# A spectral mixing kernel: the mask arrives transposed and in two planes, VectorE weights it in SBUF, and TensorE transposes the weighted mask back

## The edit

The mask is handed over transposed and with its real and imaginary parts as two planes. The squares, their sum, the logarithm and the maximum then work on it in that orientation without a transpose, and the PSUM copy QT is gone. DVE makes the transposed weighted mask from two tensors in SBUF, over all 384 rows it needs: Et holds 256 of its columns, Ex the remaining 128 for two of three chunks. PE transposes Et and Ex back into PSUM (RE_IM), and DVE copies that into En. The sum of prod over j moves from POOL to PE: four accumulating matmuls a tile into a PSUM bank (YS). `raw` has seven buffers where it had eight, wT three where it had four, squares are taken five tiles ahead where they were six, and Et is made two tiles ahead where it was one.

```diff
-RAW = 8
+RAW = 7
...
-AHEAD = 6
+AHEAD = 5
...
+def turned_planes(mask):
+
+    v = mask.view(np.float32).reshape(N, C, S, S, 2)
+    return np.ascontiguousarray(v.transpose(0, 1, 3, 4, 2)).reshape(N, C, S, 2 * S)
...
-        wT = sb("wT", P, 4, SCH, S)
+        wT = sb("wT", P, 3, SCH, S)
...
-        Et = sb("Et", P, TMJ + 1, 2, SCH, HALF)
+        Et = sb("Et", P, TMJ + 1, 2, SCH, MAIN)
+        Ex = sb("Ex", P, 2, 2, 2, S - MAIN)
...
-        prod = sb("prod", P, 2, HALF)
-        acc = sb("acc", P, 2, 2, HALF)
+        prod = sb("prod", P, 2, 2, HALF)
...
-        QT = ps("QT", P, SCH, 512)
-        WR = ps("WR", P, 3 * 512)
+        TMB = ps("TMB", P, 512)
+        YS = ps("YS", P, 512)
+        RE_IM = ps("RE_IM", P, 4 * 512)
...
+            for t in range(TILES):
+                if t % 2 == 1 and (t - 1) % (C * N) > 0:
+                    spread_z(t // N, t % N // 2)
+                if t + RAW < TILES:
+                    eng.wait_ge(Et_ready, past(t + 1))
+                    eng.wait_ge(Ex_ready, t + 1)
+                    load(t + RAW)
...
-                wait(eng, qT_ready, t - 1)
-                v = squares[:, :, :].rearrange("p m (t r) -> p m t r", r=2)
-                eng.tensor_tensor(qsum[:, j % 2, :, :], v[:, :, :, 0], v[:, :, :, 1], ALU.add).then_inc(qsum_ready, 1)
+                wait(eng, kmax_done, SCH * (t - 1))
+                eng.tensor_tensor(qsum[:, j % 2, :, :], squares[:, :, 0, :], squares[:, :, 1, :], ALU.add).then_inc(qsum_ready, 1)
...
-                eng.wait_ge(qT_ready, t + 1)
-                wait(eng, Et_ready, past(t - 3))
-                eng.activation(wT[:, j % 4, :, :], QT[:, :, 0:S], ACT.Ln, bias=tiny2[:, 0:1]).then_inc(ln_done, 1)
+                eng.wait_ge(qsum_ready, t + 1)
+                if t >= 3:
+                    eng.wait_ge(Et_ready, past(t - 2))
+                    eng.wait_ge(Ex_ready, t - 2)
+                eng.activation(wT[:, t % 3, :, :], qsum[:, j % 2, :, :], ACT.Ln, bias=tiny2[:, 0:1]).then_inc(ln_done, 1)
...
-            def sum_over_j(t, j, it, par):
-                eng.wait_ge(prod_ready, past(t + 1))
-                eng.wait_ge(acc_done, past(adds(it) + j - 1))
-                a = acc[:, par, :, :]
-                eng.tensor_tensor(a, a, prod[:, :, :], ALU.add).then_inc(acc_done, 1)
...
-            def transpose_squares(t, j):
-                eng.wait_ge(qsum_ready, t + 1)
-                for k in range(SCH):
-                    wait(eng, kmax_done, SCH * (t - 1) + k + 1)
+            def turn_mask(t, j):
+
+                eng.wait_ge(Et_ready, past(t + 1))
+                eng.wait_ge(Ex_ready, t + 1)
+                for ri in range(2):
+                    wait(eng, (En_re_ready, En_ready)[ri], t)
                     for m in range(SCH):
-                        last = turn(QT[:, k, m * P:(m + 1) * P], qsum[:, j % 2, m, k * P:(k + 1) * P])
-                last.then_inc(qT_ready, 1)
-
-            def transpose_weights(t, j):
-                eng.wait_ge(w_ready, t + 1)
-                if t % (C * N) == 2:
-                    eng.wait_ge(Et_ready, past(t))
-                wait(eng, Et_re_ready, re_done(t))
-                for m in range(SCH):
-                    for k, n in ((0, P), (1, REST)):
-                        a = WN0 + m * WIDE + k * P
-                        turn(WR[:, a:a + n], wT[0:n, j % 4, k, m * P:(m + 1) * P])
-
-            def transpose_raw(t, j, ri):
-                bank, at, stride = ((WR, RE0, HALF), (IS, 0, SLOT))[ri]
-                if ri == 1:
-                    wait(eng, Et_ready, past(t))
-                v = raw[:, j % RAW, :, :].rearrange("p m (t r) -> p m t r", r=2)
-                for k in range(SCH):
-                    for m, n in ((0, P), (1, REST)):
-                        a = at + k * stride + m * P
-                        last = turn(bank[:, a:a + n], v[0:n, m, k * P:(k + 1) * P, ri])
-                return last
+                        for k, n in ((0, P), (1, REST)):
+                            of = Et[0:n, ETSLOT[j % N], ri, k, m * P:(m + 1) * P] if m < 2 else Ex[0:n, t % 2, ri, k, :]
+                            a = 1024 * ri + m * SLOT + k * P
+                            last = turn(RE_IM[:, a:a + n], of)
+                    last.then_inc((re_psum, im_psum)[ri], 1)
+
+            def add_product(t):
+
+                eng.wait_ge(prod_ready, past(t + 1))
+                if t % N == 0:
+                    eng.matmul(YS[:, 0:2 * P], ident, zeros[:, :], start=True, stop=False)
+                for k, n in ((0, P), (1, REST)):
+                    for v, to in enumerate((ident, con("turned", ALLP))):
+                        last = eng.matmul(YS[0:n, k * P:(k + 1) * P], prod[:, t % 2, v, k * P:k * P + n], to,
+                                          start=False, stop=False)
+                if t % N == N - 1:
+                    last = eng.matmul(YS[:, 0:2 * P], ident, zeros[:, :], start=False, stop=True)
+                last.then_inc(acc_done, 1)
...
                 t = base + j
-                if it is not None:
-                    scratch(t, j, it, c, fetch)
-                    products_sm(t, j, c % 2)
-                    if c == 0 and j == 0:
-                        spread_first(it // C)
-                        return
-                    if j % 2 == 1 and not (last and j == N - 1):
-                        turn_z(t + 1, (j + 1) % N)
-                if j + 4 >= 0 and t + 4 < TILES:
-                    transpose_squares(t + 4, j + 4)
-                if j + 1 >= 0 and t + 1 < TILES:
-                    if it is not None:
-                        scratch_free(j, it, c, fetch)
-                        if j % 2 == 1 and not (last and j == N - 1):
-                            eng.wait_ge(z_copied, z_pair(it, j) + 1)
-                    transpose_raw(t + 1, j + 1, 1).then_inc(im_ready, 1)
-                if last and j == N - 1:
-                    wait(eng, Et_re_ready, re_done(min(t + 2, TILES)))
-                    eng.wait_ge(Et_ready, past(t + 1))
-                    products_tm_piece(j, 1, HALF - TMP).then_inc(tm_psum, 1)
+                first = c == 0 and j == 0
+                if not first and j + 1 >= 0 and t + 1 < TILES:
+                    turn_mask(t + 1, j + 1)
+                if it is None:
                     return
-                if j + 2 >= 0:
-                    if t + 2 < TILES:
-                        transpose_weights(t + 2, j + 2)
-                        transpose_raw(t + 2, j + 2, 0).then_inc(wr_ready, 1)
-                    if it is not None and j % TMJ == TMJ - 2:
-                        products_tm(t + 1, j + 1, it * TMH + j // TMJ).then_inc(tm_psum, 1)
-                    if it is not None and j % TMJ == TMJ - 1:
-                        products_tm_piece(j, 1, HALF - TMP).then_inc(tm_psum, 1)
+                scratch(t, j, it, c, fetch)
+                products_sm(t, j, c % 2)
+                if first:
+                    spread_first(it // C)
+                    return
+                if j % 2 == 1 and not (last and j == N - 1):
+                    turn_z(t + 1, (j + 1) % N)
+                if j % TMJ == TMJ - 2:
+                    products_tm(t + 1, j // TMJ, it * TMH + j // TMJ)
+                if j == 1 and c > 0:
+                    eng.wait_ge(u_ready, finished_within(it))
+                add_product(t - 1)
+                if j % TMJ == TMJ - 2:
+                    products_tm_piece(j // TMJ, 1, HALF - TMP).then_inc(tm_psum, 1)
...
-                    eng.tensor_tensor_reduce(expT[:, j % 2, k, :], QT[:, k, 0:S], wT[:, j % 4, k, :], 1.0, 0.0,
+                    eng.tensor_tensor_reduce(expT[:, j % 2, k, :], qsum[:, j % 2, k, :], wT[:, t % 3, k, :], 1.0, 0.0,
...
-            def mask_natural(t, j, pieces):
-                eng.wait_ge(wr_ready, t + 1)
-                if j % TMJ < 2:
-                    eng.wait_ge(tm_psum, past(pieces))
+            def mask_natural(t, j):
+                eng.wait_ge(re_psum, t + 1)
                 wait(eng, sm_psum, past(t - 1))
-                v = raw[:, j % RAW, :, :].rearrange("p m (t r) -> p m t r", r=2)
-                eng.scalar_tensor_tensor(En[:, j % 2, 0, :, :], v[:, :, 0:HALF, 0], TINY, WN, ALU.add, ALU.mult)
-                eng.tensor_tensor(En[:, j % 2, 1, :, :], v[:, :, 0:HALF, 1], WN, ALU.mult).then_inc(En_ready, 1)
-
-            def mask_transposed_re(t, j, made):
-                w = wT[:, j % 4, :, 0:HALF]
-                eng.scalar_tensor_tensor(Et[:, ETSLOT[j % N], 0, :, :], RE, TINY, w, ALU.add, ALU.mult).then_inc(made, 1)
-
-            def mask_transposed_im(t, j, made):
-                w = wT[:, j % 4, :, 0:HALF]
-                eng.wait_ge(im_ready, t + 1)
-                eng.tensor_tensor(Et[:, ETSLOT[j % N], 1, :, :], IM, w, ALU.mult).then_inc(made, 1)
+                eng.tensor_copy(En[:, j % 2, 0, :, :], RE).then_inc(En_re_ready, 1)
+                eng.wait_ge(im_psum, t + 1)
```

(175 more changed lines are left out.)

77 lines of the change are left out of this document (22 added, 55 removed).

## What the kernel has to compute

```python
def isoftmax(x, axis):
    soft = jax.nn.softmax(jnp.abs(x), axis=axis)
    return (soft * jnp.exp(1j * jnp.angle(x))).astype(x.dtype)

sig = jnp.fft.fft(x, n=S, axis=-1)
mask = isoftmax(knowledge_mask, axis=-2)
prod = sig[:, :, None] * jnp.conj(sig)[:, None]
corr = jnp.mean(jnp.fft.irfft(prod[..., :half], n=S, axis=-1), axis=-1)
sm = jnp.einsum('bics,jcst->bijct', sig, mask)
colA = sig[:, None] * sm
tm = jnp.einsum('bjct,jcst->bjcs', sig, mask)
colB = sig[:, :, None] * tm[:, None]
smearA = jnp.fft.irfft(colA[..., :half], n=S, axis=-1)
smearB = jnp.fft.irfft(colB[..., :half], n=S, axis=-1)
entangled = jnp.cos(pol) * smearA + jnp.sin(pol) * smearB
mix = jnp.exp(-0.5 * jnp.square((corr - mean_i) / std_i))[..., None]
y = jnp.sum(mix * entangled + (1.0 - mix) * x[:, :, None], axis=2) / N
```

## Where the time went without the edit

| | before |
|---|---|
| time, median of 3 runs | 2533.28 us (2529.72 to 2537.0) |
| profiled execution: time / span | 2522.91 us / 2521.1 us |
| PE busy | 2344.1 us (93%) |
| PEld busy | 2212.8 us (88%) |
| ACT busy | 2258.7 us (90%) |
| DVE busy | 2119.0 us (84%) |
| POOL busy | 2106.5 us (84%) |
| chain that ended last | PE 58%, ACT 17%, DVE 9%, issue 9%, DMA 4%, POOL 2% |
| read from HBM | 486.41 MB, 207 GB/s over the span |
| mean granted clock of PE | 0.987 of full speed |

### One profiled run, no edit

The page is one execution under the profiler, slowest core; times in us unless marked ns, Lnnn a source line. Parts: engine busy times, 40 slices in busy tenths (PEclk is TensorE's granted clock), DMA queues, the critical chain, the costliest instruction groups (busy, mean ns, idle before and its releaser), DMA issues.

```text
span 2521.1 us, 67542 instructions
## 1 busy us (share of the span) xinstructions
PE 2344.1 (93%) x24762; PEld 2212.8 (88%) x24762; DVE 2119.0 (84%) x5567; ACT 2258.7 (90%) x3440; POOL 2106.5 (84%) x1920
## 2 busy tenths in 40 slices
PE   3999999999899999999989999999998999999997
PEld 2898998989889989999988899989988989899896
DVE  5788888888788888888878888888887888888886
ACT  5899999999799999999969999999997999999993
POOL 3789899888588898889858889898985888889984
PEclk9999999999899999999989999999999999999999
DMA  6577676676467667767647667676774667667672
GB/s 219 169 226 215 214 233 217 212 233 208 160 196 227 219 212 231 224 206 234 214 147 219 214 219 218 222 223 207 230 218 151 213 218 228 213 216 228 213 221 53
DMA packets 286161, 525.87 MB, mean 209 GB/s; under 512 B 16777, under 2 KB 150281, under 8 KB 285705
## 3 DMA queue, kind: packets, MB, share of 16 engines
q1 hardware_dynamic: 285832, 521.55, 66.0%
HBM read 486.41 MB, written 35.07 MB: 207 GB/s over the span
## 4 chain that ended last, share of the span: by engine, by line
PE 58%; ACT 17%; DVE 9%; issue 9%; DMA 4%; POOL 2%; SPq 1%; DVEq 0%; ACTq 0%; POOLq 0%
PE IS L729 18%; PE WR L687 11%; PE QT L687 8%; PE IS L687 6%; PE WR L753 6%; ACT squares L418 5%; ACT wT L424 5%; ACT expT L435 4%; DVE expT L1008 4%; PE IS L849 3%; PE IS L878 2%; ACT wT L429 2%; DMA z_rows<-zrow 2%; DMA zspread<-z_rows 2%; PE IS L859 2%
## 5 line engine op out<-in xcount | busy, mean ns | idle before, releaser
L546 POOL TENSOR_TENSOR qsum<-squares 128x1152 f32<-128x1152 f32 x352 | 742.8, 2110 | 99.5 <-ACT squares L418 99.3
L418 ACT ACTIVATE squares<-raw 128x2304 f32<-128x2304 f32 x352 | 743.0, 2111 | 12.1 <-POOL qsum L546 12.1
L552 POOL TENSOR_TENSOR wT<-wT,expT 128x768 f32<-128x768 f32 x352 | 645.4, 1834 | 106.0 <-ACT expT L435 104.9
L435 ACT ACTIVATE expT<-expT,negk 128x384 f32<-128x384 f32 x1056 | 638.8, 609 | 44.7 <-DVE negk L1013 42.3
L1008 DVE CUSTOM_DVE_ANT_0 expT<-QT,wT 128x384 f32<-128x384 f32 x1056 | 529.5, 551 | 106.5 <-ACT wT L429 81.7
L424 ACT ACTIVATE wT<-QT,tiny 128x1152 f32<-128x1152 f32 x352 | 428.5, 1217 | 61.0 <-PE QT L687 58.5
L729 PE MATMUL IS<-En,sig_even 128*128 128x193 f32 x2304 | 424.7, 334 | 27.7 <-DVE prod L1057 26.9
L687 PE MATMUL QT<-cst,qsum 128*128 128x128 f32 x3168 | 412.0, 276 | 23.7 <-POOL qsum L546 17.0
L729 PEld LDWEIGHTS IS<-En,sig_even 128*128 128x128 f32 x2304 | 372.3, 190 | 55.4 <-issue 54.3
L429 ACT ACTIVATE wT<-wT 128x1152 f32<-128x1152 f32 x352 | 410.9, 1167 | 11.1
L687 PEld LDWEIGHTS QT<-cst,qsum 128*128 128x128 f32 x3168 | 361.0, 143 | 30.0 <-issue 17.6
(11 more groups left out here) (161 smaller groups left out, 3151.7 us busy)
## 6 DMA issues: line engine op xcount, KB each, us to landing
raw<-L_knowledge_mask SPq DMA_DIRECT2D x352, 1152.0 KB, 7.2
zspread<-z_rows SPq DMA_DIRECT2D x344, 193.0 KB, 3.4
z_rows<-zrow SPq DMA_DIRECT2D x344, 96.5 KB, 3.1
dft<-dft_table SPq DMA_DIRECT2D x1, 1152.0 KB, 16.4
xall<-x SPq DMA_DIRECT2D x1, 576.0 KB
out<-xall SPq DMA_DIRECT2D x1, 576.0 KB, 4.9
cst<-consts_table SPq DMA_DIRECT2D x1, 516.0 KB
xall<-x SPq DMA_DIRECT2D x1, 480.0 KB
```

The lines of the kernel that those rows point to most:

```text
L418: eng.activation(squares[:, :, :], raw[:, j % RAW, :, :], ACT.Square).then_inc(squares_ready, 1)
L435: e = eng.activation(a, a, ACT.Exp, bias=negk[:, j % 4, k:k + 1], accum_out=zsum[:, j % 4, k:k + 1])
L546: eng.tensor_tensor(qsum[:, j % 2, :, :], v[:, :, :, 0], v[:, :, :, 1], ALU.add).then_inc(qsum_ready, 1)
L552: eng.tensor_tensor(w[:, 0:2, :], w[:, 0:2, :], e[:, 0:2, :], ALU.mult)
```

## A guess before measuring

The prediction took DVE's two-SBUF-input operations and POOL's operations, waiting for each other, to bound the kernel at 8.7 us a tile: 352 x 8.7 + 135 = about 3200 us, range 2850 to 3480.

## On the chip

New time over old: 1.5011, so slower.

| | before | after |
|---|---|---|
| time, median | 2534.81 us (2529.72 to 2537.0, 4 runs) | 3800.91 us (3798.25 to 3815.33, 4 runs) |
| ratio, 95% interval | | 1.5011 [1.4966, 1.5055] |
| span of the profiled execution | 2521.1 us | 3798.2 us |
| DVE busy, and span less busy | 2119.0 us, 402.1 us | 3419.6 us, 378.6 us |

What follows compares the result with a forecast made beforehand.

Steps and rivals of the forecast that it cites:

- DVE's own work: DVE per tile, nothing in its way: 7.04 us, of which 2.74 us for the transposed mask where two operations took 1.52.
- The pace: Time of a tile: 8.7 us, taken between DVE alone (7.04) and DVE and POOL in turns (9.57).
- The rest of the sum: Start and layer ends, outside the 352 tiles: 135 us, kept from the kernel before.
- The strongest case on the other side: DVE and POOL side by side, DVE's operations shorter from SBUF, ACT's 6.39 us a tile left: 2385 us; faster given 0.06.

## Review

### Why the prediction was right in kind and too low

**The main cause.** The change gives DVE seven operations a tile that read both inputs from SBUF: three of the maximum, and four that make the transposed mask (the mask operations below). Such an operation and a POOL operation that reads SBUF do not run at the same time: 256 elements take 0.42 us alone and 1.43 us in the mean for the first of the two operations of this size. That waiting is recorded as length of the operations. With the second input of the four mask operations taken from PSUM (a block of ones for the weights) and nothing else changed, the kernel took 2884.3 us where the change has 3800.9; with POOL filling constants where it read and summed or multiplied, 2809.7 us. So some 920 of the 1266 us lost (3800.9 - 2534.8) are this exclusion. The recorded lengths agree: the four mask operations last in the mean 1.695 + 1.434 + 0.778 + 1.143 = 5.05 us a tile, and 2.73 us when POOL does not read, which is 2.32 us x 352 = 818 us; the three of the maximum add 3 x (0.673 - 0.551) x 352 = 129 us.

The Trainium skill, SBUF — State Buffer, section "Who interferes with whom", says that a DVE instruction with two SBUF inputs contends with a GpSimd instruction that reads SBUF, and not with one that only writes it. The runs agree with both halves: 1.43 us against 0.42 for 256 elements with a reading POOL, 0.42 with a writing one.

**DVE's own work: right.** The prediction put DVE's own work, with nothing in its way, at 7.04 us a tile, with 2.74 us for the four mask operations. Unheld, the four measured 0.945 + 0.416 + 0.416 + 0.950 = 2.73 us, and DVE's busy time in the run where POOL only writes was 2497.5 / 352 = 7.1 us a tile, start and layer ends included. Against the 1.52 us that two operations took before, the work alone is 1.21 x 352 = 426 us of busy time. That is the second cause, and probably most of what remains when POOL does not read (2810 us against 2547): DVE was then busy for 454 of 500 us in mid-layer. No run took this work away by itself.

**The pace: the step that failed.** The prediction added POOL's 5.18 us a tile and the 4.39 us of DVE's two-input operations to 9.57 us, what a tile needs if the two work in turns; DVE's one-input work is left out of this sum, as if all of it were hidden beside POOL. It then took this as the upper end and DVE alone (7.04 us) as the lower, and went on with 8.7 us, because starts might overlap. Measured in mid-layer: 10.4 us, above the upper end. The missing 1.7 us a tile are 352 x 1.7 = 598 us, practically the whole distance from 3200 to 3801 us.

- The sum in turns was a floor, not an upper end. Where two kinds of work exclude each other, a tile cannot be shorter than both together, but for the overlap of starts. That overlap is small: a mask operation that was held ended 0.82 us (768 elements) or 0.28 us (256) after POOL's, where alone it takes 0.95 or 0.42, so 0.13 or 0.14 us are saved each time. In one tile followed in the trace three operations were held, so that is 0.4 us, and the prediction had set 0.87 us against the sum. What did overlap had been counted already: from 1000 to 1500 us DVE's other operations were busy for 160 us, and for 94 of these POOL was busy too.
- The floor itself was too low. POOL's sum was taken over at 2.11 us; on two planes it takes 2.63 us with nobody in its way, which raises 9.57 to 10.1. Letting POOL add neighbouring elements in place of two planes brought the sum back to 2.10 us and the kernel to 3633.8 us, 167 us less.

The 0.3 us between 10.1 and the measured 10.4, about 110 us in all, stay open. The order of the work does not help to save anything: POOL's sum may start only when DVE has the maximum of an earlier tile, since both work on the two buffers of qsum; before, a copy in PSUM stood between them. POOL waited 304 us in total for that, and the end of its sum and its products then fall on the mask operations, which come next in DVE's program. The tile followed in the trace shows the chain: the sum, a mask operation, the product, a mask operation, the second product and a mask operation end at 1207.36, 1208.18, 1209.84, 1210.12, 1210.58 and 1210.86 us, each only after the other engine has let go. That this dependence sets the phase was read from the trace and not tried by itself.

**The rest of the sum: right.** With 352 x 10.4 = 3661 us, some 137 us are left of the span for the start and the layer ends; the prediction had 135. The pace is not known finely enough for the closeness to mean more than that: 0.05 us a tile are 18 us.

**The strongest case on the other side** was that the two engines run side by side and ACT's 6.39 us a tile are left, 2385 us. Even with the reads of POOL's sum and products taken away, the kernel took 2810 us: DVE's own 7.1 us a tile are already more than ACT's, and its operations are not shorter from SBUF (0.42 us for 256 elements, 0.41 with one input from PSUM).

**What the prediction did not speak of: PE's clock.** The granted clock fell from 0.987 to 0.81 in the mean, and PE waited 152 of 500 us in mid-layer for the transposed mask. With 30 more transposes a tile the clock was 0.947 and the time 3844 us (ratio 1.5076 [1.5031, 1.5121] against 1.5011 [1.4966, 1.5055]): no gain, though the added work costs time of its own.

### What to carry to other kernels

Before moving a DVE operand from PSUM to SBUF, count the SBUF inputs that each DVE operation then has, and look at what POOL reads at that time: in this kernel that one property, at the same number of elements, was worth 917 us of 3801. Add DVE's two-input operations and POOL's operations that read SBUF, each at its length in the new layout, and take this sum as the floor of a tile, not as its upper end: here it was 10.1 us, and a tile took 10.4. In the profile look for the waiting in the lengths of one shape (256 elements: 0.42, 0.81, 2.03 us), since DVE's idle time hardly changed (402 us before, 379 after).

### What the runs showed of the hardware beyond that

POOL's sum of 1152 elements took 2.10 us when its two inputs were interleaved neighbours and 2.63 us when they were two planes 384 elements apart, with the same operation and output. The layout in planes looks tidier, and costs POOL a quarter more for this sum. The Trainium skill, GPSIMD Engine Reference, section "Elementwise — side-by-side cycle accounting", puts a two-input operation at about 2.6 cycles an element, because both inputs share one read port. By its 1.2 GHz that would be an estimated 2.5 us here, which is near the 2.63 us of the planes and not the 2.10 us of the neighbours, for which the measurement decides.

A constant filled by POOL into 1152 elements took 1.06 us and did not lengthen a DVE operation with two SBUF inputs (0.41 us for 256 elements beside it).
